# The second attention's heads: divided in PSUM, their halves made unit by unit by ScalarE and VectorE

### What is the reference?

```
def _L1_xattn_ref(x, latents, mask, g_x, b_x, g_l, b_l, Wq, Wkv, Wout, g_o, b_o):
    xn, ln = layer_norm(x, g_x, b_x), layer_norm(latents, g_l, b_l)
    q = einsum('bnd,de->bne', ln, Wq)
    k, v = split(einsum('bnd,de->bne', concatenate([xn, ln], axis=1), Wkv), 2)
    sim = einsum('bhid,bhjd->bhij', q * DIM_HEAD ** (-0.5), k)
    attn = softmax(where(full_mask, sim, max_neg), axis=-1)
    out = einsum('bhij,bhjd->bhid', attn, v)                  # the heads
    out = einsum('bne,ed->bnd', out.transpose(0, 2, 1, 3).reshape(b, m, INNER), Wout)
    return layer_norm(out, g_o, b_o)
...
x = x + tanh(g_xattn[0]) * _L0_xattn_ref(_layernorm(x), ctx_1024, ctx_1024, ...)
x = x + tanh(g_ffn[0]) * _L0_ffn_ref(_layernorm(x), ...)
x = x + tanh(g_xattn[1]) * _L1_xattn_ref(ctx_1024, _layernorm(x), mask_BxS2_bf1, ...)
x = x + tanh(g_ffn[1]) * _L1_ffn_ref(_layernorm(x), ...)      # two of eight experts for each row
```

### Which lines change?

The division now writes its result over the mix in PSUM. ScalarE makes the high part of each unit from there, after the values of unit n + 3; VectorE makes the low part of each unit from there, ahead of the next maximum; GpSimd makes none. TensorE's next mix waits for the low part of the unit before, and the transposing DMAs for two units each. The buffer of the divided heads in SBUF is gone.

```diff
--- before.py
+++ after.py
@@ -1147,7 +1147,6 @@
     vh_l, vh_c = m.sb("vh_l", [S, 2, H, DK1 + 1], FP16), m.sb("vh_c", [C, 2, H, DK1 + 1], FP16)
     vl_l, vl_c = m.sb("vl_l", [S, 2, H, DK1 + 1], FP16), m.sb("vl_c", [C, 2, H, DK1 + 1], FP16)
     recip = m.sb("recip", [S, HG])
-    heads_out = w.ctx[:, 16:32].rearrange("p (u t) d -> p u (t d)", u=2).rearrange("p u (h k) -> p u h k", k=DK1)
     heads_h, heads_l = m.sb("heads_h", [S, 2, 2, DK1 * H // 2], FP16), m.sb("heads_l", [S, 2, 2, DK1 * H // 2], FP16)
     turned_h, turned_l = m.sb("turned_h", [D, 2, H // 2, S], FP16), m.sb("turned_l", [D, 2, H // 2, S], FP16)
     out, zn, normed_x = w.ctx[:, 0:2 * BATCH], w.ctx[:, 2 * BATCH:3 * BATCH], w.ctx[:, 3 * BATCH:4 * BATCH]
@@ -1210,6 +1209,11 @@
         for b in range(B + ROUTED):
             body(b)
 
+    def rows_of(heads, t, g):
+
+        at = HG * DK1 * (g % 2)
+        return heads[:, t % 2, g // 2, at:at + HG * DK1].rearrange("p (h k) -> p h k", k=DK1)
+
     def batch(k):
 
         return slice(BATCH * k, BATCH * k + BATCH)
@@ -1237,13 +1241,6 @@
             pool.wait_ge(scaled, k + 1)
             pool.wait_ge(biased, k + 1)
             pool.tensor_tensor(rows, zn[:], rows, ALU.add).then_inc(summed, 1)
-
-        def heads_low(t, half):
-            whole = heads_out[:, t % 2, 8 * half:8 * half + 8].rearrange("p h k -> p (h k)")
-            pool.wait_ge(heads_hi, 2 * t + half + 1)
-            if t >= 2:
-                pool.wait_ge(turned_in[t % 2], 64 * (t // 2))
-            pool.tensor_tensor(heads_l[:, t % 2, half], whole, heads_h[:, t % 2, half], ALU.subtract).then_inc(heads_lo, 1)
 
         link = linker(pool, pchain)
 
@@ -1321,10 +1318,6 @@
             for g in range(G):
                 if b < B:
                     probs_low(b, g)
-                if g == 1 and 1 <= b <= B:
-                    heads_low(b - 1, 1)
-                if g == 3 and b < B:
-                    heads_low(b, 0)
                 if b < BATCHES and g == 0:
                     add_bias(b)
                 k = ending(b, 6)
@@ -1363,10 +1356,10 @@
 
     def sync(sp):
         def heads(t, half):
-            sp.wait_ge(heads_hi, 2 * t + half + 1)
+            sp.wait_ge(heads_hi, G * t + 2 * half + 2)
             sp.dma_start_transpose(turned_h[:, t % 2, 4 * half:4 * half + 4, :],
                                    heads_h[:, t % 2, half]).then_inc(turned_in[t % 2], 16)
-            sp.wait_ge(heads_lo, 2 * t + half + 1)
+            sp.wait_ge(heads_lo, G * t + 2 * half + 2)
             sp.dma_start_transpose(turned_l[:, t % 2, 4 * half:4 * half + 4, :],
                                    heads_l[:, t % 2, half]).then_inc(turned_in[t % 2], 16)
 
@@ -1436,7 +1429,7 @@
             pe.wait_ge(p_split, b * G + (g + 1))
             pe.wait_ge(v_out, b * G + (g + 1))
             if late(b * G + g):
-                pe.wait_ge(normed, b * G + g)
+                pe.wait_ge(heads_lo, b * G + g)
             for h in range(HG):
                 v = HG * g + h
                 products = [(ph_l[:, g % 2, h], vh_l[:, u, v]), (ph_l[:, g % 2, h], vl_l[:, u, v]), (pl_l[:, g % 2, h], vh_l[:, u, v]),
@@ -1557,12 +1550,11 @@
                                       ACT.Copy, scale=1.0 / WS)
             last.then_inc(v_hi, 1)
 
-        def heads_high(t, half):
-            whole = heads_out[:, t % 2, 8 * half:8 * half + 8].rearrange("p h k -> p (h k)")
-            act.wait_ge(normed, G * t + 2 * half + 2)
+        def heads_high(t, g, u):
+            act.wait_ge(normed, G * t + g + 1)
             if t >= 2:
-                act.wait_ge(turned_in[t % 2], 64 * (t // 2))
-            act.activation(heads_h[:, t % 2, half], whole, ACT.Copy).then_inc(heads_hi, 1)
+                act.wait_ge(turned_in[u], 64 * (t // 2))
+            act.activation(rows_of(heads_h, t, g), mix[:, :, 0:DK1], ACT.Copy).then_inc(heads_hi, 1)
 
         def copy_out(t):
             act.wait_ge(projected, t + 1)
@@ -1617,14 +1609,12 @@
                     copy_out(b - 2)
                 if n < UNITS:
                     exp(*unit(n))
-                if g == 1 and 1 <= b <= B:
-                    heads_high(b - 1, 1)
-                if g == 3 and b < B:
-                    heads_high(b, 0)
                 if n + 2 < UNITS:
                     t_high(*unit(n + 2))
                 if n + VALUES_AHEAD < UNITS:
                     values_out(*unit(n + VALUES_AHEAD))
+                if 1 <= n <= UNITS:
+                    heads_high(*unit(n - 1))
                 k = ending(b, 6)
                 if k is not None and g == 1:
                     out_norm(k)
@@ -1673,10 +1663,12 @@
             dve.wait_ge(mixed, b * G + (g + 1))
             dve.reciprocal(recip[:], mix[:, :, DK1]).then_inc(nchain, 1)
             dve.wait_ge(nchain, b * G + (g + 1))
-            if late(b, 2) and g == 0:
-                dve.wait_ge(heads_lo, (b - 1) * 2)
-            dve.tensor_tensor(heads_out[:, u, HG * g:HG * g + HG], mix[:, :, 0:DK1],
-                              recip[:].unsqueeze(2).broadcast_to([S, HG, DK1]), ALU.mult).then_inc(normed, 1)
+            dve.tensor_tensor(mix[:, :, 0:DK1], mix[:, :, 0:DK1], recip[:].unsqueeze(2).broadcast_to([S, HG, DK1]),
+                              ALU.mult).then_inc(normed, 1)
+
+        def heads_low(t, g, u):
+            dve.wait_ge(heads_hi, G * t + g + 1)
+            dve.tensor_tensor(rows_of(heads_l, t, g), mix[:, :, 0:DK1], rows_of(heads_h, t, g), ALU.subtract).then_inc(heads_lo, 1)
 
         def statistics(t):
 
@@ -1749,6 +1741,8 @@
             for g in range(G):
                 n = b * G + g
 
+                if 2 <= n <= UNITS + 1:
+                    heads_low(*unit(n - 2))
                 if n + 1 < UNITS:
                     maximum(*unit(n + 1))
                 if g == 0 and 1 <= n <= UNITS:
```

### What did one profiled run look like?

One profiled execution on the slowest core, in us unless ns is written; L12 is line 12 of the kernel. 1 busy time (PEld: TensorE's weight loads), 2 busy tenths in 40 slices (PEclk: granted clock), 3 DMA queues, 4 the chain that ended last, 5 costly groups with the idle time before them and its releaser, 6 DMA issues.

```text
span 1315.7 us, 36275 instructions
## 1 busy us (share of the span) xinstructions
PE 1031.8 (78%) x13317; PEld 810.3 (62%) x13317; DVE 875.5 (67%) x2479; ACT 858.1 (65%) x1791; POOL 873.4 (66%) x994
## 2 busy tenths in 40 slices
PE   1569899985886469999999999999999970377760
PEld 1445777772554248888887878788787850255540
DVE  5789788885886866666675666667676741355545
ACT  0569899982664548888887878788788851134340
POOL 1160799982676737678678788787878886255551
PEclk9759555556997579999999999999999985598995
DMA  9994000000122001111212222121211212233326
GB/s 219 262 284 111 8 16 16 16 17 3 41 41 49 1 0 34 31 30 30 46 34 56 37 34 55 34 59 30 57 36 36 57 42 54 46 72 68 72 54 192
DMA packets 210048, 78.37 MB, mean 60 GB/s; under 512 B 149663, under 2 KB 206154, under 8 KB 209883
## 3 DMA queue, kind: packets, MB, share of 16 engines
q1 hardware_dynamic: 190075, 61.96, 22.3%
q0 software_dynamic: 4544, 8.67, 2.2%
q10 hardware_dynamic: 15264, 5.51, 1.7%
HBM read 14.15 MB, written 30.47 MB: 34 GB/s over the span
## 4 chain that ended last, share of the span: by engine, by line
PE 46%; POOL 6%; issue 4%; DVE 3%; DMA 1%; ACT 1%; SPq 1%; another core or an unknown queue 1%; POOLq 0%; ACTq 0%; DVEq 0%
PE bank L1399 11%; PE bank L1445 6%; PE bank L1883 5%; PE bank L1427 4%; PE bank L1431 4%; PE bank L1428 4%; PE bank L1429 4%; PE bank L1469 3%; PE bank L1416 3%; PE bank L1895 3%; POOL tokens L1317 2%; DVE X L1964 1%; POOL attention_pl_l L1223 1%; POOL attention_pl_c L1223 1%
## 5 line engine op out<-in xcount | busy, mean ns | idle before, releaser
L1661 DVE TENSOR_REDUCE attention_negmax<-bank 128x2 f16<-128x410 f32 x256 | 137.7, 579 | 156.8 <-PE bank L1416 153.9
L1223 POOL TENSOR_TENSOR attention_pl_l<-attention_probs_l,attention_ph_l 128x512 f16<-128x512 f32 x128 | 148.6, 1161 | 91.2 <-ACT attention_ph_l L1544 89.2
L636 POOL TENSOR_TENSOR attention_probs_l<-attention_probs,attention_probs_h 77x512 f16<-77x512 f32 x128 | 145.5, 1153 | 52.7 <-ACT attention_probs_h L718 48.5
L1223 POOL TENSOR_TENSOR attention_pl_c<-attention_probs_c,attention_ph_c 77x512 f16<-77x512 f32 x128 | 147.9, 1155 | 0.0
L1986 POOL DMA_INDIRECT outputs<-layer_kv,experts_ids x78 | 79.2, 1015 | 78.3 <-ACT layer_kv L1926 57.5
L1431 PEld LDWEIGHTS bank<-identh,attention_negmax 128*128 128x128 f16 (+1 forms) x1024 | 84.1, 108 | 56.9 <-issue 2.1
L1399 PE MATMUL bank<-layer_kv,ah 128*128 128x128 f16 x1024 | 108.4, 220 | 11.9 <-PEq L2099 11.8
L1445 PE MATMUL bank<-attention_vh_l,attention_ph_l 128*128 128x65 f16 x512 | 95.7, 195 | 17.8 <-POOL attention_pl_c L1223 17.8
L1399 PE MATMUL bank<-v1h,layer_kv 128*128 128x256 f16 (+1 forms) x512 | 105.9, 274 | 1.6 <-DVE attention_vl_c L1668 1.6
L1655 DVE SCALAR_TENSOR_TENSOR attention_tl<-bank,attention_th 128x512 f16<-128x512 f32 x128 | 87.8, 686 | 23.0 <-ACT attention_th L1535 22.9
L1544 ACT ACTIVATE attention_probs_l<-bank 128x512 f32<-128x512 f32 x128 | 76.3, 596 | 38.3 <-PE bank L1431 36.9
(11 more groups left out here) (365 smaller groups left out, 4024.2 us busy)
## 6 DMA issues: line engine op xcount, KB each, us to landing
tokens<-blank SPq DMA_DIRECT2D x1, 18360.0 KB, 71.0
ctx<-outputs SPq DMA_DIRECT2D x8, 512.0 KB, 4.8
X<-in_x SPq DMA_DIRECT2D x4, 512.0 KB, 8.9
attention_pay<-attention_pay SPq DMA_DIRECT2D x8, 256.0 KB
out<-X ACTq DMA_DIRECT2D x8, 256.0 KB, 4.3
attention_turned_h<-attention_heads_h SPq DMA_TRANSPOSE x96, 2.2
attention_turned_l<-attention_heads_l SPq DMA_TRANSPOSE x96, 2.4
outputs<-layer_kv,experts_ids POOLq DMA_INDIRECT x78
```

What stands on the lines that cost most here:

```text
L636: pool.tensor_tensor(probs_l[:, n % SLOTS], probs[:, n % 2], probs_h[:, n % SLOTS], ALU.subtract).then_inc(p_split, 1)
L1223: last = pool.tensor_tensor(low[:, g % 2], whole[:, g % 2], high[:, g % 2], ALU.subtract)
L1661: last = dve.tensor_reduce(negmax[:, g, 2 * i:2 * i + 2], score[i], AX.X, ALU.max, negate=True)
```

### How long did it take before?

| | |
|---|---|
| time, median of 3 runs | 1314.19 us (1313.93 to 1316.48) |
| the profiled execution's own time | 1317.85 us |
| its span | 1315.7 us |
| second attention, 600 to 1000 us of the span: granted TensorE clock | 0.98 to 1.00 |
| the same stretch, busy in each 100 us: TensorE | 97.0 to 97.4 us |
| ScalarE | 81.9 to 82.9 us |
| GpSimd | 75.9 to 84.7 us |
| VectorE | 65.1 to 68.6 us |
| exponentials of four units in a row begin at | 833.52, 839.03, 843.20, 847.36 us |
| TensorE's waits for GpSimd's low parts, by stretches of 80 us from 640 on | 2.5, 2.3, 2.4, 2.2, 2.4 us |

### What was predicted before the run?

The prediction took TensorE to set the pace in the second attention, at 4.17 us a unit (5.5 with a projection). It summed 1314.2 - 2.3 + 1.4 = 1313.3 us, range 1305 to 1324.

### Did it help?

Run time went up by 0.66%.

The changed kernel takes 1323.1 us (median of 10 runs, 1320.0 to 1325.8), the kernel before in the same runs 1314.1 us (1311.8 to 1316.5). The ratio is 1.0066, 95% interval 1.0053 to 1.0079: slower by 0.66%, which is 8.7 us of the 1314.1 (the medians differ by 9.0). The forecast was 1313.3 us.

The account below looks back on a forecast made before the run.

Parts of the forecast that it names:

- GpSimd's relief brings TensorE nothing in the usual wait: Second attention: the usual 2.2 us wait, once a batch, has no low part of the heads in its chain; waits stay.
- Two low parts fewer in GpSimd's queue at the end give back 2.3 us: Attention's end: low parts of 1.15 and 1.16 us leave GpSimd's queue ahead of the next batch's payload; 2.3 us back.
- VectorE's 0.42 us fits into 0.53 us of idle time ahead of the maximum, so it costs nothing: VectorE, each unit: 0.42 us added fits, narrowly, into 0.53 us idle before the maximum, even where it also does statistics.
- ScalarE's exponentials start 0.3 us later: ScalarE, each unit: waiting for the division, then a high part of about 0.35 us, starts exponentials some 0.3 us later.
- The charge of 1.4 us for seven batches: Second attention: later exponentials, which TensorE needs later still, charged at 0.2 us in each of seven batches, about 1.4 us.
- The way to the other side: Loop longer than a unit, low part delays VectorE's maximum: 0.1 us in 128 units, less 2.3: 1324 us; slower given 0.32.

### Why was the forecast wrong?

The main cause: the mix of values now waits for the heads' low part, and VectorE makes that part too late in its queue. In some rounds of each batch (four sequences, 16 units) it stands behind the statistics, the top-two search or the index search, and the queue as a whole is pushed back because ScalarE's high part waits for a division that itself stands behind the intermediate's low part. With both orders turned (division first, low part right behind the values' low parts) and all else of the change kept, the ratio to the kernel before went from 1.0066 to 0.9986. The low part moved alone gave 1.0027, the division moved alone 1.0019: each gives back over half, since the largest of the three gaps that come back in every batch (0.33 us) needs both late places. In the trace TensorE's idle times of 0.1 to 1 us before a mix sum to 6.8 us in 92 units of the changed kernel, 1.7 us before the change, and 0.5 us with both orders turned.

The sum had 2.3 us given back at the end and 1.4 us charged for late exponentials, so it came out below the kernel before, and the time went the other way. The measured 1323.1 us lies at the upper edge of the stated range.

**GpSimd's relief brings TensorE nothing in the usual wait: right.** The claim was that no low part of the heads lies in the chain of TensorE's long waits. The five long waits inside the attention, 2.2 to 2.7 us each, sum to 11.9 us before and 11.8 us after, and the longest of all, at the attention's end, stayed at 5.7 us. What was overlooked is a short wait right behind three of the long ones, 0.2 us long and 0.4 us with what goes along with it. In the chain of the kernel before GpSimd's low part of the heads does lie ahead of it (start us, us, what):

```profile
851.33 1.11 POOL attention_heads_l L1246
...
855.95 0.91 PE bank L1445 x24
```

These three gaps are gone in the changed kernel and with both orders turned, 1.2 us in all.

**Two low parts fewer in GpSimd's queue at the end give back 2.3 us: wrong, it was 0.3 us.** The two low parts of 1.15 and 1.16 us left GpSimd's queue, but what GpSimd had to wait for moved too. ScalarE's high part of the last unit now stands ahead of the normalising of x for the next payload; it waits, by the program, for the division of the last mix (the row names no releaser), and the payload waits behind it. ScalarE's timeline, then GpSimd's, of the kernel after:

```profile
1086.95 0.38 ACT L1557 ACTIVATE attention_heads_h<-bank 128x256 f16<-128x256 f32 x1 [7.45 <-issue]
1087.23 1.63 ACT L1580 ACTIVATE ctx<-X,attention_shift,attention_rstd 128x128 f32<-128x128 f32 x4
...
1089.60 0.15 POOL L1271 IOTA attention_pay<- 128x8 int32 x1 [1.86 <-ACT attention_pay L1591]
```

With x normalised first, GpSimd's idle time fell from 1.86 to 0.22 us and the path from the last low part of the probabilities to the table from 48.85 to 47.64 us (49.17 before the change). The Trainium skill, page "PSUM — Partial Sum Buffer", section "Engine vs sequencer instructions", states that the queues of ScalarE, VectorE and GpSimd are strictly first in, first out; the 7.45 us of idle time ahead of the high part, with ready work behind it, agree.

**VectorE's 0.42 us fits into 0.53 us of idle time ahead of the maximum, so it costs nothing: the step that failed.** The size was right (406 ns) and the room was read from one unit. Two things were missed. The room has to hold in the fullest unit of a batch, the one with the top-two search. The trace of the kernel before already shows none there; VectorE's maximum follows the search without idle time:

```profile
965.66 0.37 DVE L1714 MAX8 attention_top<-attention_gate 128x8 f32<-128x8 f32 x4
966.02 1.08 DVE L1661 TENSOR_REDUCE attention_negmax<-bank 128x2 f16<-128x410 f32 x2
```

In the changed kernel VectorE runs in that unit from 965.51 to 969.63 us without a break, with the low part at the end. And the reader who matters is not only the maximum: by the changed wait the mix needs the low part, so it has to be early, not merely fit. The term for this step was nothing; the idle times ahead of the mix grew by 5.9 us over the whole attention.

**ScalarE's exponentials start 0.3 us later: right in size, incomplete in effect.** Where nothing else disturbs, they are 4.45, 4.30 and 3.75 us apart between two projections instead of 4.17, so up to 0.4 us late. That alone costs little: with only the high parts made per unit in the kernel before, the ratio is 1.0013. But the late exponentials delay the intermediate's high part, this VectorE's next low part, and so what stands at the end of VectorE's queue. The charge of 1.4 us for seven batches stood for the wrong thing: the cost is the 5.9 us of idle time ahead of the mix, to which this delay and the late place of the low part both belong.

**The way to the other side named a loop longer than a unit and a low part that holds VectorE up, with 0.1 us lost in each of 128 units, at 1324 us** (its terms add up to 1324.7). The time came out there (1323.1) and the loop is real, at 4.29 us against 4.17. But that the number fits is in part luck. It is not 0.1 us in each unit: a projection lengthens every fourth unit to 5.5 us and resets the loop, and most of the loss comes in three units of 16. It comes by the mix, which waits for the low part, and not by a late maximum, and the 2.3 us taken off were 0.3.

Not settled: in the profiled executions the attention grew by 7.6 us, and 5.9 us of that are idle times before the mix. Another 1.0 us fell to scores by key at the lower clock (in four units against two), and 0.7 us to neither. Whether short gaps make such units more frequent, or chance does, one profile of each cannot tell; with both orders turned there was one such unit. The rest of the measured 8.7 us, 1.1 us, these two executions do not place: the one of the kernel before took 1317.9 us, 3.7 more than its median.

### What carries over to other kernels?

When a result stays in PSUM until a second engine has read it, every step of that reading becomes a step before the next matmul: give it a place in its engine's queue by who waits for it, ahead of work that nobody waits for soon. Check the room in the fullest unit of the longest period, not in a typical one, and add up the loop over the engines against the pace of the bound engine. Where a helper is relieved, look at what its queue waited for, and at what the new owner's wait holds up behind it.

### What did the hardware show?

- VectorE's subtraction over 256 columns took 385 to 425 ns (median 410) in all 128 cases with one input in PSUM and one in SBUF. With both inputs in SBUF the median was 411 ns, but in 29 of 128 cases it took longer than 450 ns, up to 3.24 us, always beside a busy GpSimd.
- Writing the division over its input in PSUM costs 432 ns against 424 ns into SBUF; ScalarE's high part took 382 ns from PSUM and 418 ns from SBUF.
- After some waits of about 2.3 us, and not after others of the same length, the granted clock was near half, the 1.2 GHz level (0.54 in a stretch of 1.7 us of the kernel before, 0.56 and 0.59 in two stretches of 2 us of the kernel after), and one unit's scores by key took up to 1.65 us longer than their 1.74.
